# Centring x on ScalarE in eight 64-wide operations in the residual stage of a graph network

## What was changed

In `CONV_RES` alone, VectorE scales the row sums by -1/64 and hands the result to ScalarE, which adds it to x as the bias of eight Identity activations, one for each 64-wide piece of the tile, and then waits for its own last one before it squares. VectorE's subtraction of the mean is gone from this stage; the other stages keep it.

```diff
@@ ScalarE
                 if live and k in LN_RELU + ROUNDS:
                     after(act, "f_z" if k in ROUNDS else "f_sqin", k, m)
+                    if k == CONV_RES:
+                        for j in range(GB):
+                            ins = nc.scalar.activation(xc[:, q, j * D:(j + 1) * D], xnew[:, q, j * D:(j + 1) * D], ACT.Identity, bias=mean[:, q, j:j + 1])
+                        ins.then_inc(s["f_cent"], 1)
+                        after(act, "f_cent", k, m)
                     after(act, "f_var", k, m, 2)
                     nc.scalar.activation(sq[:, q % 2, :], (z if k in ROUNDS else xc)[:, q, :], ACT.Square).then_inc(s["f_sq"], 1)
@@ VectorE
                     link(nc.vector.tensor_reduce(mean[:, q, :], xn, AX_X, ALU.add))
-                    link(nc.vector.tensor_scalar(mean[:, q, :], mean[:, q, :], 1.0 / D, None, ALU.mult))
                     after(dve, "f_out", k, m, S4)
-                    nc.vector.tensor_tensor(b3(xc[:, q, :]), xn, spread(mean[:, q, :]), ALU.subtract).then_inc(s["f_sqin"], 1)
+                    if k == CONV_RES:
+                        nc.vector.tensor_scalar(mean[:, q, :], mean[:, q, :], -1.0 / D, None, ALU.mult).then_inc(s["f_sqin"], 1)
+                    else:
+                        link(nc.vector.tensor_scalar(mean[:, q, :], mean[:, q, :], 1.0 / D, None, ALU.mult))
+                        nc.vector.tensor_tensor(b3(xc[:, q, :]), xn, spread(mean[:, q, :]), ALU.subtract).then_inc(s["f_sqin"], 1)
```

More of the change, by code:

```diff
@@ L218, in gnn_kernel @@
                  "f_sel f_agg f_add f_trans f_evac f_mm f_z f_sqin f_sq f_var f_std f_pre f_x f_out "
-                 "f_cat f_gtr f_gev f_gmm f_gin f_gate chz chx chr chn sel_made go const_in iota mask oh_ready oh_used deg_done root_done norm_done zero_ready zero_out zero_pay f_h0  "
+                 "f_cat f_gtr f_gev f_gmm f_gin f_gate chz chx chr chn f_cent sel_made go const_in iota mask oh_ready oh_used deg_done root_done norm_done zero_ready zero_out zero_pay f_h0  "
                  "chain dchain sq_ready std_ready "
@@ L287, in gnn_kernel @@
         KINDS["f_h0"] = (FIRST,)
+        KINDS["f_cent"] = (CONV_RES,)
         KINDS |= {"f_pre": (ROUND_A, ROUND_B, ROUND_C), "f_x": WRITES_X, "f_out": tuple(range(10))}
@@ L1190, in _ @@
             Z_LINKS = {CONV_A: 2, CONV_B: 2, CONV_GATE: 2, CONV_RES: 2, ATT_RES: 2, ROUND_A: 1, ROUND_B: 1, ROUND_C: 1, LAST: 1}
-            X_LINKS = {k: 3 if k == CONV_GATE else 2 for k in LN_RELU}
+            X_LINKS = {k: 2 for k in LN_RELU} | {CONV_GATE: 3, CONV_RES: 1}
             N_LINKS = {k: 2 for k in LN_RELU} | {CONV_RES: 1} | {k: 3 for k in ROUNDS} | {LAST: 4}
```

## The computation

```python
def _layernorm(x, axis=-1, eps=1e-05):
    m = jnp.mean(x, axis=axis, keepdims=True)
    v = jnp.var(x, axis=axis, keepdims=True)
    return (x - m) / jnp.sqrt(v + eps)
...
    h = jnp.maximum(_layernorm(x, axis=-1), 0.0)
    x = x + _L1_gnn_ref(h, edge_index, L1_gnn_W1, L1_gnn_b1, L1_gnn_W2, L1_gnn_b2)
    h = jnp.maximum(_layernorm(x, axis=-1), 0.0)
    x = x + _L2_gnn_ref(h, edge_index, L2_gnn_Wq, L2_gnn_Wk, L2_gnn_Wv)
```

## Where the time went without the edit

| what | value |
|---|---|
| time, median of 3 runs (lowest to highest) | 7581.83 us (7574.43 to 7594.92) |
| the profiled execution: its time, its span | 7575.47 us, 7573.7 us |
| VectorE busy in the whole span | 5889.1 us, 78% |
| ScalarE busy | 4088.9 us, 54% |
| TensorE matmuls busy | 5564.0 us, 73% |
| stage of the change: first and last start of its xnew, 100 in all | 3281.8 and 3908.9 us |

### Its profile

One profiled execution on the slowest core, in us unless ns is written; L12 is line 12 of the kernel. 1 busy time (PEld: TensorE's weight loads), 2 busy tenths in 40 slices (PEclk: granted clock), 3 DMA queues, 4 the chain that ended last, 5 costly groups with the idle time before them and its releaser, 6 DMA issues.

```text
span 7573.7 us, 167362 instructions
## 1 busy us (share of the span) xinstructions
PE 5564.0 (73%) x44512; PEld 5209.2 (69%) x44513; DVE 5889.1 (78%) x10729; ACT 4088.9 (54%) x7485; POOL 4670.2 (62%) x4327
## 2 busy tenths in 40 slices
PE   6640002998999979977756666667997997997887
PEld 4110002998888969977756666667997997997777
DVE  7988686555999955579966777776997997997988
ACT  3000275444888844434433333334997997995444
POOL 3788203775544157666637777764775775775772
PEclk9975556999999989999987666777998998998999
DMA  2015366775777667778852333334775775775776
GB/s 64 1 51 199 119 211 198 227 226 188 237 231 230 218 186 227 227 222 268 266 166 74 88 89 84 88 86 154 223 221 174 224 223 171 223 224 175 232 228 190
DMA packets 678742, 1350.02 MB, mean 178 GB/s; under 512 B 138154, under 2 KB 139586, under 8 KB 678534
## 3 DMA queue, kind: packets, MB, share of 16 engines
q1 hardware_dynamic: 540550, 1218.34, 46.6%
q0 software_dynamic: 137984, 129.13, 10.1%
HBM read 926.70 MB, written 420.26 MB: 178 GB/s over the span
## 4 chain that ended last, share of the span: by engine, by line
DVE 27%; POOL 24%; issue 16%; PE 16%; DMA 7%; ACT 7%; DVEq 1%; ACTq 1%; SPq 0%; POOLq 0%
POOL ring L630 12%; PE pC L1510 11%; POOL sorted_d L637 7%; DVE var L1205 5%; DMA ring<-table,src_row 5%; POOL ring L619 4%; DVE z L1222 3%; PE pB L1529 3%; ACT tnew L757 2%; DVE xc L1279 2%; DVE xc L1280 2%; DMA sel<-sel_d 2%; ACT hh L750 2%; DVE z L1226 2%; DVE mean L1258 2%
## 5 line engine op out<-in xcount | busy, mean ns | idle before, releaser
L619 POOL DMA_INDIRECT ring<-table,src_row x3136 | 3169.9, 1011 | 2204.2 <-DMA table<-tnew 951.8
L1510 PE MATMUL pC<-ring,sel 128*128 x25600 | 3053.6, 278 | 1013.8 <-DMA ring<-table,src_row 691.0
L1510 PEld LDWEIGHTS pC<-ring,sel 128*128 128x128 f32 x25600 | 2952.1, 194 | 1146.5 <-issue 1131.5
L735 ACT CAST sel<-sel 128x2048 f32<-128x2048 bf16 x800 | 1513.4, 1892 | 465.2 <-DMA sel<-sel_d 302.4
L1213 DVE TENSOR_TENSOR asum<-pC,own 128x512 f32<-128x512 f32 x800 | 553.3, 692 | 681.2 <-PE pC L1510 650.8
L779 ACT ACTIVATE sq<-xc 128x512 f32<-128x512 f32 x400 | 250.4, 626 | 1076.7 <-DVE xc L1261 1076.7
L763 ACT COPY aT<-pA 128x512 f32<-128x512 f32 x800 | 455.8, 570 | 599.1 <-PE pA L1519 599.0
L637 POOL DMA_INDIRECT sorted_d<-asum,aT x392 | 567.9, 1449 | 234.5 <-issue 128.3
L1222 DVE TENSOR_TENSOR z<-pB,dinv 128x512 f32<-128x512 f32 x800 | 547.9, 685 | 172.8 <-PE pB L1529 165.6
L630 POOL DMA_INDIRECT ring<-table,src_key x392 | 470.1, 1199 | 228.7 <-issue 119.2
L757 ACT ACTIVATE tnew<-xc,dinv 128x64 f32<-128x64 f32 x2400 | 605.1, 334 | 8.9 <-DVE xc L1281 1.6
(11 more groups left out here) (226 smaller groups left out, 7789.7 us busy)
## 6 DMA issues: line engine op xcount, KB each, us to landing
sel<-sel_d SPq DMA_DIRECT2D x800, 512.0 KB
table<-tnew SPq DMA_DIRECT2D x900, 256.0 KB, 2.9
own<-table SPq DMA_DIRECT2D x800, 256.0 KB
xres<-xnew SPq DMA_DIRECT2D x300, 256.0 KB
xt<-xres SPq DMA_DIRECT2D x300, 256.0 KB
sel_d<-sel SPq DMA_DIRECT2D x100, 512.0 KB, 2.7
xt<-in_x SPq DMA_DIRECT2D x200, 256.0 KB
ring<-table,src_row POOLq DMA_INDIRECT x3136
```

Source lines behind the costliest of these rows:

```text
L619: pool.indirect_dma_start(ring[:, (b % RB) * U + j, :], None, table[k - 1], bass.IndirectOffsetOnAxis(ap=row["src"][:, b * U + j:b * U + j ...
L735: nc.scalar.copy(sel32[:, q % 2].rearrange("p k n -> p (k n)"), sel[:, q].rearrange("p k n -> p (k n)")).then_inc(s["f_sel"], 1)
L1510: ins = nc.tensor.matmul(pC[q % 2][:, j * D:j * D + width], sel32[:, q % 2, 2 * j + e, :], columns[:, bass.ds(spot[2 * j + e], width)], st ...
```

## A guess before measuring

VectorE's program-order chain, waiting for ScalarE's square, bounds the residual stage: 2.85 us replace 1.55, so a turn grows 1.3 us to 7.6; 99 turns give 129 us. Expected 7708 us, 8 times in 10 between 7672 and 7765.

## Timing with the edit

Slower: a run takes 2.0% more time than it did.

The change makes the kernel slower: 7731.73 us (7715.25 to 7749.15, 4 runs) against 7581.8 us (7574.43 to 7594.92, 4 runs), a ratio of 1.0196 with a 95% interval of 1.017 to 1.0223. In a second set of runs on one chip it took 7731.8 us against 7598.38 us, a ratio of 1.0185 (1.0159 to 1.0212).

The account below looks back on a forecast made before the run.

Parts of the forecast that it names:

- The part of ScalarE: Residual stage, mean to var: centring 2.02 us, hand-over about 0.1, square 0.63, 0.1 back, together 2.85 us.
- a hand-over: On ScalarE, from the eight centring operations to its own square: about 0.1 us.
- the way back: From the end of ScalarE's square to VectorE's var: 0.1 us.
- The 1.3 us: Growth of a residual-stage turn, to 7.6 us; 99 turns make 129 us, less a little at the ends.
- 2.85 us after: Time from the mean through ScalarE's centring and square back to var, claimed for the changed kernel.
- 1.55 us before: Kernel before: centring, reciprocal and tnew on VectorE, from the start of the centring to var.
- The terms as given (3.03, 1.82 and 2.85 us): VectorE's chain: var to next xnew 3.03 us, xnew to scaled mean 1.82, then mean to var through ScalarE 2.85.
- some 5.3 us: VectorE's busy time per group of rows in the residual stage after losing the 0.69 us centring.
- the fourth: The prediction's place for the convolution with the residual, 3282 to 3909 us, 6.33 us a group.
- The price of the eight operations: ScalarE's eight 64-wide centring operations per group take 2.02 us together, as eight of that width do in the round stages.
- The clock: TensorE, idler after the change, could drop its clock and push the time up; no size or chance of its own.
- The other side: VectorE's next var need not wait for this square: 69 us saved, 7513 us; faster by over 0.3% had chance 0.04.

## Afterwards

### Why the prediction was right

The main cause: after the change VectorE stands still for 2.00 us in each turn of the residual stage (155.8 us in 78 turns), waiting for the square of the tile whose mean it has just handed over, while only 0.69 us of its own work and 0.04 us of gaps are gone. The turn grew from 6.33 to 7.60 us, 125.3 us over the stage, of the 150 us that the kernel lost (7581.8 to 7731.7 us).

- **The part of ScalarE stands in VectorE's loop.** The prediction held that eight 64-wide operations (2.02 us), a hand-over, the square (0.63) and the way back would stand between the mean and var, with only reciprocal and tnew to cover them. So it was: from the end of the mean to var it took 2.91 us in the timeline after, 1.68 before. The three ways between, two of which the prediction put at about 0.1 us each, were 0.03 us (mean to centring), 0.11 (centring to square) and 0.12 (square to var). Shown by runs on both sides. With one 512-wide operation of 0.72 us in place of the eight (with the mean of one node for all eight), the wait fell to 0.70 us and the turn to 6.34. The same eight operations added to the kernel before, where ScalarE was idle, cost nothing (ratio 0.9994, interval 0.9978 to 1.0009).
- **The size.** A turn was forecast to grow by 1.3 us and grew by 1.27; 129 us were forecast for the stage, 125.3 measured. That it came so close is in part luck. The 1.3 us is 2.85 us after less 1.55 us before, but the 1.55 us was counted from the start of the centring and the 2.85 us from the end of the mean, 0.13 us earlier; over the same stretch it was 2.91 less 1.68, 1.23 us in the turns read. The terms as given (3.03, 1.82 and 2.85 us) add up to 7.70 us and not to the 7.6 us of the forecast; they were read in a turn of 6.53 us where the mean is 6.33. VectorE's work after the change was put at some 5.3 us; 5.84 less 0.69 is 5.15, and 5.16 was measured. And the stage was called the fourth: it is the fifth of the ten, the fourth convolution. None of this moves the mechanism.
- **The price of the eight operations.** The prediction took it from a round stage, where eight 64-wide operations lasted 2.02 us; the centring took 2.02 us as well. The Trainium skill, "ScalarE: Activation LUTs", section "What ACT_TABLE_LOAD costs", gives about 280 ns plus 0.833 ns an element for an activation with a bias from memory and an overlap of 93 ns between neighbours. This case agrees: by estimate from these figures of the Trainium skill that is 333 ns for 64 elements, 2.01 us for eight and 706 ns for 512; measured were 333 ns, 2.02 us and 722 ns.
- **What failed: the rest of the kernel was taken as unchanged.** The forecast of 7708 us had nothing in it for the time outside the stage, and the kernel took 7732 us, 24 us more, though still inside the range of 7672 to 7765. Outside the stage the two traces of the changed kernel are 48 and 30 us longer than the trace before. Part is scatter: the kernel before with more work on ScalarE is 16 us longer there too, and three sets of runs of the kernel before have medians 17 us apart. Part recurs in each kernel that centres on ScalarE: in attention (1177 to 1185 us against 1167 to 1168) and in the last round (633 to 649 against 626, at a clock of 0.93 to 0.95 against 0.96 to 0.97). In attention TensorE waited longer for gathered rows (379.7 us after, 352.6 before). What in the change causes it stays open.
- **The clock.** The prediction allowed that TensorE, with more idle time, could lose clock and push the time up. It lost clock (1.00 to 0.89 in the stage) but pushed nothing there: VectorE had no wait for TensorE in it, and the clock was 1.00 again, with 5.66 us a turn, once the waits were gone.
- **The other side.** If VectorE did not come to wait at var, the saved 0.69 us was to count in full, 69 us. It comes near that, but moving var, std, reciprocal and tnew one turn later was not enough (6.85 us a turn, 7668.7 us): the cast of sel stood behind the centring and held up TensorE. With the cast moved ahead of the centring as well, a turn took 5.66 us, the stage 66 us less than before any change, and the kernel 7544.2 us against 7594.9. That this gain is the centring's and not the new order's is argued and not run: before the change VectorE never waited for ScalarE or TensorE in this stage.

The Trainium skill, "Perfetto Trace Analysis", section "Optimizing Scalar/DVE Operations", says that with a saturated VectorE it may make sense to hand work to ScalarE. Here both ends of that "may" were measured: VectorE was 92% busy, the same transfer cost 2.0% in the old order of work, and the kernel with it was 0.64% faster than before in the new one.

### What to carry to other kernels

Before work is moved from the busiest engine to an idle one, follow the tile: if the busy engine wants it back before it has enough other work to cover the trip, all of the trip that is left uncovered joins its loop, and its busy share falls (here from 92% to 68%) though nothing else got busy enough to be the limit. The remedy is to ask for the result a turn later, and then to look at what now stands behind the moved work on the engine that received it. Two engines that wait for each other in every turn, in a stretch where none is near full (76% at most), were the mark of it here.

### What the runs showed of the hardware

An activation with a bias read from memory (Identity) took 722 ns at 128x512 where the square of the same size, without one, took 629; the two differ in their function as well.

TensorE's granted clock in the residual stage was 1.00 (2.4 GHz throughout) in the four kernels with turns of 5.66 to 6.34 us, 0.95 at 6.85 us and 0.89 at 7.60 us, so there part of the time at 1.2 GHz. Before the change every aggregation of 32 products between 3600 and 3720 us took 3.78 us, each after 0.9 to 1.7 us of idling. After it every second one did so, after 0.6 to 1.1 us of idling, and those between took 5.2 to 5.4 us, after 2.7 to 2.8 us:

```profile
3606.32 5.19 PE L1519 MATMUL pC<-ring,sel 128*128 x32 [2.75 <-ACT sel L736]
```

The last gap alone does not decide it: with var one turn later, an aggregation that began at 3610.53 after a gap of 2.82 us took 5.29 us, and the one at 3625.30 after a gap of 3.09 us took 3.78.
